# Laying s by pixel quadrant: a 1x1-convolution and projection kernel with 16 small moves a step and outputs from four 32-row tiles

### Which function is being tuned?

```python
residual = _bn_lrelu(_conv1x1(x, w0, b0), g0, be0, m0, v0)        # C -> K
out = _bn_lrelu(_conv1x1(residual, w1, b1), g1, be1, m1, v1)      # K -> K
out = _bn_lrelu(_conv1x1(out, w2, b2), g2, be2, m2, v2)
sub = out + residual                                              # "s"
Vt = sub.reshape(b_, K, hw)
Vt = Vt / (L1_EPS + jnp.sum(jnp.abs(Vt), axis=2, keepdims=True))
mat_inv = jnp.linalg.inv(jnp.einsum('bkn,bjn->bkj', Vt, Vt))
proj = jnp.einsum('bkj,bjn->bkn', mat_inv, Vt)
pf = jnp.einsum('bkn,bcn->bkc', proj, xf)
out = jnp.einsum('bkn,bkc->bcn', Vt, pf)
```

### What does the change do?

- s, r_quad and o2 lie with one pixel quadrant on each 32 partitions, the 64 channels in two halves of 32 side by side. The third convolution writes 32-row pieces, ScalarE takes it in two operations a step, and the absolute sums too.
- r, which the first convolution makes in the old layout, is copied from partition to partition by 16 DMAs of 32 KB a step, issued by SyncE between the loads of x.
- VectorE turns s from SBUF to SBUF; TensorE's turn and the copy out of PSUM are gone.
- An output is now two times four products of 32 rows, one for each quadrant, into four banks, and the two halves of the channels add up there. It fills two of the three bank pairs.
- The store buffers are laid over x and the turned tiles: two of 4 MB instead of three of 1 MB. The first is stored in two parts, the others whole, by four DMAs each.
- The steps of the inverse that go between the layouts (the sums of |s|, the scales, the last product) take a few more small operations.

```diff
-    X_SLOTS, OUT_SLOTS = 3, 3
-    STORES = HALVES * T
-    GROUPS = CT * STORES
+    NARROW = CH // QUADS
+    X_SLOTS, OUT_SLOTS = 3, 2
...
+        r = sb("r", [P, 2, QUADS, HALF])
+        r_quad = sb("r_quad", [P, 2, HALVES, CH])
+        o1 = sb("o1", [P, HALVES, QUADS, NARROW])
+        o2 = sb("o2", [P, HALVES, CH])
+        s_all = sb("s_all", [P, T, HALVES, CH])
+        abs_out = sb("abs_out", [P, CH], BF16)
+        l1_parts = sb("l1_parts", [P, HALVES, T])
...
+        out_s = [xs[:, 1:3].rearrange("p s ct k n -> p (s ct k n)"),
+                 turned[:].rearrange("p s m g -> p (s m g)")[:, 0:QUADS * HALVES * CT * CH]]
+        out_s = [o.rearrange("p (i h ct n) -> p i h ct n", i=QUADS, h=HALVES, ct=CT) for o in out_s]
...
+        def bank_pair(half):
+            return (out_ps, conv_ps[:, 0:2], conv_ps[:, 2:4])[half % PAIRS]
+        def out_place(half):
+            t, ct, u = half // 2 // CT, half // 2 % CT, half % 2
+            return out_s[t // HALVES % OUT_SLOTS][:, 2 * u:2 * u + 2, t % HALVES, ct]
+        def stored_until(f):
+            return 16 * QUADS * (len(range(f % OUT_SLOTS, f + 1, OUT_SLOTS)) + (f % OUT_SLOTS == 0))
+        def place_free(eng, half):
+            f = half // 2 // CT // HALVES
+            if f == 0:
+                eng.wait_ge(xt_ready, PIECES * (T - 1))
+            elif f == 1:
+                eng.wait_ge(gram_done, T)
+            else:
+                eng.wait_ge(out_stored[f % OUT_SLOTS], stored_until(f - OUT_SLOTS))
...
+            def move_r(t):
+                sp.wait_ge(r_ready, t + 1)
+                wait(sp, s_ready, t - 1)
+                for c in range(HALVES):
+                    for kh in range(HALVES):
+                        here = slice((c * HALVES + kh) * SIDE, (c * HALVES + kh + 1) * SIDE)
+                        for i in range(QUADS):
+                            sp.dma_start(r_quad[i * SIDE:(i + 1) * SIDE, t % 2, kh, c * HALF:(c + 1) * HALF],
+                                         r[here, t % 2, i]).then_inc(r_moved[t % 2], 16)
+            def taken(half):
+                for last in (half - 1, half):
+                    sp.wait_ge(out_evac[taken_by(last)], taken_until(last))
+            def store(f):
+                b, first = f * HALVES // STEPS, f * HALVES % STEPS // HALVES * QUADS
+                if f == 0:
+                    for h in range(HALVES):
+                        taken(2 * CT * (h + 1) - 1)
+                        for i in range(QUADS):
+                            sp.dma_start(out_steps[b, first + i, :, h].rearrange("p ct n -> p (ct n)"),
+                                         out_s[0][:, i, h].rearrange("p ct n -> p (ct n)")
+                                         ).then_inc(out_stored[0], 16)
+                    return
+                taken(2 * CT * HALVES * (f + 1) - 1)
+                for i in range(QUADS):
+                    sp.dma_start(out_steps[b, first + i].rearrange("p h ct n -> p (h ct n)"),
+                                 out_s[f % OUT_SLOTS][:, i].rearrange("p h ct n -> p (h ct n)")
+                                 ).then_inc(out_stored[f % OUT_SLOTS], 16)
...
-            for t in range(1, T):
+            for t in range(1, X_SLOTS):
                 load_x(t)
-            for j in range(STORES):
-                store(j)
+            for t in range(T):
+                if X_SLOTS <= t + 2 < T:
+                    load_x(t + 2)
+                move_r(t)
+            for f in range(SETS):
+                store(f)
...
                 mm.then_inc(conv1_done, 1)
             def conv2(t):
                 pe.wait_ge(o1_ready, t + 1)
                 if t + 1 < T:
                     pe.wait_ge(r_ready, t + 2)
...
+                for kh in range(HALVES):
+                    for h in range(HALVES):
+                        own = slice(h * K, (h + 1) * K)
+                        for i in range(QUADS):
+                            mm = nc.tensor.matmul(
+                                conv_ps[i * SIDE:(i + 1) * SIDE, 2 + h, kh * HALF:(kh + 1) * HALF],
+                                w12[own, 1, kh * SIDE:(kh + 1) * SIDE], o1[own, :, i], start=True, stop=True)
                 mm.then_inc(conv2_done, 1)
...
+            def output(n, kh):
+                t, ct = n // CT, n % CT
+                b = t // STEPS
+                if kh == 0:
+                    if n % (CT * STEPS) == 0:
+                        pe.wait_ge(proj_ready, HALVES * (b + 1))
+                    for half in (2 * n, 2 * n + 1):
+                        if half >= PAIRS:
+                            pe.wait_ge(out_evac[taken_by(half - PAIRS)], taken_until(half - PAIRS))
+                for i in range(QUADS):
+                    own = slice(i * SIDE, (i + 1) * SIDE)
+                    mm = nc.tensor.matmul(bank_pair(2 * n + i // 2)[:, i % 2, :],
+                                          proj[own, b, kh, ct * P:(ct + 1) * P], s_all[own, t, kh],
+                                          start=(kh == 0), stop=(kh == HALVES - 1))
+                if kh == HALVES - 1:
+                    mm.then_inc(out_ready, 1)
...
-                if last is not None:
-                    turn_s(last)
...
-            output(0)
+            pe.wait_ge(o2_ready, HALVES * T)
+            output(0, 0)
+            output(0, 1)
             for n in range(len(INVERSE)):
                 inverse(1, n)
-                output(n + 1)
-            for n in range(GAP, GROUPS):
-                output(n)
+                output(1 + n // 2, n % 2)
+            for n in range(CT + len(INVERSE), 2 * GROUPS):
+                output(n // 2, n % 2)
...
-                wait(act, s_ready, t - 1)
-                nc.scalar.activation(
-                    r[:, t % 2].rearrange("p (m i a) -> p i m a", i=QUADS, a=SIDE),
-                    conv_ps[:, :, 0:HALF].rearrange("p i (m a) -> p i m a", a=SIDE), ACT.Prelu,
-                    bias=bn_bias[:, 0:1], scale=bn_scale[:, 0:1], alpha=SLOPE).then_inc(r_ready, 1)
+                wait(act, r_moved[t % 2], MOVES * (t // 2))
+                nc.scalar.activation(r[:, t % 2], conv_ps[:, :, 0:HALF], ACT.Prelu, bias=bn[:, 1, 0:1],
+                                     scale=bn[:, 0, 0:1], alpha=SLOPE).then_inc(r_ready, 1)
...
-                nc.scalar.activation(o2[:], conv_ps[:, 2:4, :].rearrange("p c n -> p (c n)"), ACT.Prelu,
-                                     bias=bn_bias[:, 2:3], scale=bn_scale[:, 2:3], alpha=SLOPE
-                                     ).then_inc(o2_ready, 1)
+                for kh in range(HALVES):
+                    nc.scalar.activation(
+                        o2[:, kh].rearrange("p (c h n) -> p h c n", c=HALVES, h=HALVES),
+                        conv_ps[:, 2:4, kh * HALF:(kh + 1) * HALF].rearrange("p h (c n) -> p h c n", c=HALVES),
+                        ACT.Prelu, bias=bn_quad[:, kh, 1:2], scale=bn_quad[:, kh, 0:1], alpha=SLOPE
+                        ).then_inc(o2_ready, 1)
...
+            def evac_output(half):
+                act.wait_ge(out_ready, half // 2 + 1)
+                place_free(act, half)
+                nc.scalar.activation(out_place(half), bank_pair(half)[:], ACT.Copy).then_inc(out_evac["act"], 1)
...
-                nc.vector.tensor_tensor(s_all[:, t], r[:, t % 2], o2[:], ALU.add).then_inc(s_ready, 1)
...
+                dve.wait_ge(o2_ready, HALVES * (t + 1))
+                dve.wait_ge(r_moved[t % 2], MOVES * (t // 2 + 1))
+                nc.vector.tensor_tensor(s_all[:, t], r_quad[:, t % 2], o2[:], ALU.add).then_inc(s_ready, 1)
+            def turn_s(t):
+                dve.wait_ge(s_ready, t + 1)
+                wait(dve, gram_done, t - 1)
+                nc.vector.transpose(
+                    turned[:, t % 2, :, C:GW].rearrange("p m (kh k) -> p kh m k", k=SIDE),
+                    s_all[:, t].rearrange("p kh (m a) -> p kh m a", a=SIDE)).then_inc(s_turned, 1)
...
```

More of the change, by code:

```diff
@@ L42 @@
 PER_TURN = 5
+STEPS_IN_ORDER = 9
 PIECES = 4
@@ L45 @@
 LOADS = 16 * SPACED
-GAP = len(INVERSE) + 1
+MOVES = 16 * HALVES * HALVES * QUADS
 PAIRS = 3
@@ L57, in projection_kernel @@
     T = B * STEPS
-    X_SLOTS, OUT_SLOTS = 3, 3
-    STORES = HALVES * T
-    GROUPS = CT * STORES
+    NARROW = CH // QUADS
+    X_SLOTS, OUT_SLOTS = 3, 2
+    SETS = T // HALVES
+    GROUPS = CT * T
     INVERSE_TURN = STEPS + 2
@@ L76, in projection_kernel @@
         vecs = sb("vecs", [P, 5, 3])
-        bn_scale = sb("bn_scale", [P, 3])
-        bn_bias = sb("bn_bias", [P, 3])
+        bn = sb("bn", [P, 2, 3])
+        bn_quad = sb("bn_quad", [P, HALVES, 2])
         bn_tmp = sb("bn_tmp", [P, 2, 3])
@@ L84, in projection_kernel @@
         turned = sb("turned", [P, 2, CHUNKS, GW])
[L85 to L92, removed]
+        r = sb("r", [P, 2, QUADS, HALF])
[5 more added lines that the diff above has]
+        l1_parts = sb("l1_parts", [P, HALVES, T])
+        gram_s = sb("gram_s", [P, GW])
+        l1_s = sb("l1_s", [P, HALVES, 2])
```

(119 more changed lines are left out.)

55 lines of the change are left out of this document (12 added, 43 removed).

### Where does the old version spend its time?

One profiled execution on the slowest core, in us unless ns is written; L12 is line 12 of the kernel. 1 busy time (PEld: TensorE's weight loads), 2 busy tenths in 40 slices (PEclk: granted clock), 3 DMA queues, 4 the chain that ended last, 5 costly groups with the idle time before them and its releaser, 6 DMA issues.

```text
span 311.3 us, 7484 instructions; the slowest of 8 cores (306.2 to 311.3 us)
## 1 busy us (share of the span) xinstructions
PE 259.6 (83%) x3372; PEld 135.1 (43%) x3372; DVE 161.9 (52%) x237; ACT 122.2 (39%) x128; POOL 2.7 (1%) x10
## 2 busy tenths in 40 slices
PE   0366996999999999999999999999998966667560
PEld 0233662654654664664664765443333222212210
DVE  0351753745746755877876858754332234343431
ACT  0134343443344245145244343507756543332321
POOL 0100000000000000000000000000000000000000
PEclk9999999999999999999999999999999999999995
DMA  5999175555665673453662700005999999999995
GB/s 143 320 307 310 47 208 173 165 153 184 208 211 158 179 261 111 173 188 106 251 198 82 266 2 2 1 2 223 349 348 358 345 340 353 349 349 357 356 353 236
DMA packets 22543, 67.92 MB, mean 218 GB/s; under 512 B 1776, under 2 KB 1904, under 8 KB 18416
## 3 DMA queue, kind: packets, MB, share of 16 engines
q1 hardware_dynamic: 22016, 67.12, 64.5%
q10 hardware_dynamic: 496, 0.34, 0.4%
HBM read 33.89 MB, written 33.55 MB: 217 GB/s over the span
## 4 chain that ended last, share of the span: by engine, by line
PE 64%; DMA 22%; DVE 6%; ACT 3%; issue 2%; ACTq 1%; SPq 0%; DVEq 0%
PE gram_ps L290 23%; DMA out_steps<-out_s 19%; PE conv_ps L246 18%; PE out_ps L275 5%; PE conv_ps L267 5%; PE conv_ps L257 4%; PE conv_ps L339 3%; DMA w0T<-w_t 3%; DVE out_s L500 2%; ACT out_s L430 2%; PE out_ps L339 2%; PE inv_ps L310 1%; DVE turned L480 1%; DVE turned L491 1%; ACT r L402 1%
## 5 line engine op out<-in xcount | busy, mean ns | idle before, releaser
L290 PE MATMUL gram_ps<-turned 128*64 128x320 f32 x512 | 78.9, 438 | 3.7 <-DVE turned L480 2.4
L480 DVE STREAM_TRANSPOSE turned<-xs 128x1024 f32<-128x1024 f32 x64 | 75.3, 1217 | 4.1 <-DMA xs<-x_steps 4.1
L246 PE MATMUL conv_ps<-xs,w0T 32*64 32x256 f32 x2048 | 61.3, 386 | 14.1 <-DMA w0T<-w_t 12.7
L246 PEld LDWEIGHTS conv_ps<-xs,w0T 32*64 32x64 f32 x2048 | 47.3, 135 | 24.1 <-issue 15.0
L339 PE MATMUL conv_ps<-s_all,proj 64*128 64x512 f32 x168 | 45.2, 627 | 13.9 <-ACT out_s L430 13.7
L290 PEld LDWEIGHTS gram_ps<-turned 128*64 128x64 f32 x512 | 35.9, 137 | 38.1 <-issue 13.9
L402 ACT ACTIVATE r<-conv_ps,bn_bias,bn_scale 128x1024 f32<-128x1024 f32 x16 | 19.3, 1205 | 73.5 <-PE conv_ps L246 73.5
L430 ACT ACTIVATE out_s<-conv_ps 128x1024 f32<-128x1024 f32 x30 | 30.5, 1023 | 33.1 <-DMA out_steps<-out_s 24.6
L487 DVE TENSOR_TENSOR s_all<-r,o 128x1024 f32<-128x1024 f32 x16 | 19.5, 1221 | 34.9 <-ACT o L416 34.9
L416 ACT ACTIVATE o<-conv_ps,bn_bias,bn_scale 128x1024 f32<-128x1024 f32 x16 | 19.3, 1205 | 38.7 <-PE conv_ps L267 38.7
L491 DVE COPY turned<-out_ps 128x1024 f32<-128x1024 f32 x16 | 19.6, 1224 | 19.7 <-PE out_ps L275 19.7
(11 more groups left out here) (62 smaller groups left out, 99.0 us busy)
## 6 DMA issues: line engine op xcount, KB each, us to landing
xs<-x_steps SPq DMA_DIRECT2D x64, 512.0 KB, 7.6
out_steps<-out_s SPq DMA_DIRECT2D x32, 1024.0 KB, 7.6
w0T<-w_t ACTq DMA_DIRECT2D x4, 64.0 KB, 8.1
w<-w_t ACTq DMA_DIRECT2D x2, 32.0 KB, 7.1
vecs<-vec_cols ACTq DMA_DIRECT2D x1, 7.5 KB, 6.9
```

The source lines that it names most:

```text
L246: mm = nc.tensor.matmul(conv_ps[c * K:(c + 1) * K, i, 0:HALF], w0T[own, k, ct], xs[own, t % X_SLOTS, ct, k, c * HALF:(c + 1) * HALF], star ...
L290: mm = nc.tensor.matmul(gram_ps[c * K:(c + 1) * K, 0:GW], turned[:, t % 2, c * PER_HALF + q, C:GW], turned[:, t % 2, c * PER_HALF + q, :], ...
L480: nc.vector.transpose(turned[:, t % 2, own, 0:C].rearrange("p m (j b) -> p m j b", b=SIDE), xs[:, t % X_SLOTS].rearrange("p ct k (m a) -> ...
```

### How fast was the old version?

| | before |
|---|---|
| median of 3 runs | 313.88 us (313.75 to 315.09) |
| profiled execution, its own time | 313.11 us |
| span of its slowest core (core 2) | 311.3 us |
| spans of the 8 cores | 306.2 to 311.3 us |
| mean granted TensorE clock | 0.987 to 0.991 |
| busy: TensorE, VectorE, ScalarE | 259.6, 161.9, 122.2 us |
| the 64 loads of x / the 32 stores | 512 KB each / 1024 KB each |
| HBM read, written | 33.89 MB, 33.55 MB |

### What was expected?

TensorE bounds the kernel up to the last Gram product, the stores from the first store on; 311.3 - 16.4 + 16.6, some 2 us for the time and as much for late moves and drains: 316 us, range 306 to 330.

### Faster or slower?

The edit cost 19.4% of the run time.

| | before | after |
|---|---|---|
| median of four executions | 313.88 us (313.75 to 315.09) | 375.97 us (373.69 to 387.24) |
| median of those that are compared | 313.88 us (four) | 374.64 us (three, 373.69 to 377.29) |
| profiled execution, its own time | 313.11 us | 373.69 us |
| span of its slowest core | 311.3 us | 371.9 us |
| mean granted TensorE clock of the cores | 0.987 to 0.991 | 0.918 to 0.959 |

The changed kernel is slower: ratio 1.194 (95% interval 1.186 to 1.203). On the slowest core the part up to the first output product grew by 38.3 us and the part behind it by 22.3 us; together that is the 60.6 us of the spans.

A forecast was written before the change was run, and what follows sets the result against it.

The forecast's parts named there:

- the price of an issue: SyncE's store and load queue: 0.37 to 0.47 us for each issue of the 16 added moves a turn.
- they just fit: SyncE's queue: 16 moves and four loads fill 7.4 to 9.4 us of a turn of some 10.1 us.
- moves of 0.7 us an issue: Counter-case on the store and load queue: the queue becomes the bound, over 340 us; no chance of its own given.
- TensorE's relief: Front: turning s leaves TensorE, some 1.03 us net sixteen times; last Gram product near 192.5 us instead of 208.87.
- the output stage: After the last Gram product: filling two of three bank pairs starves the stores; 118 to 120 us instead of 102.4.
- VectorE stays off the path: Front: VectorE swaps its copy for a transpose of the same size, so it does not bound the turn.

### Why was the prediction wrong?

**The main cause.** The kernel became 61 us slower (374.6 us, the median of the three executions that are compared, instead of 313.9), and two thirds of that come from issuing 16 more DMAs a step from one queue. The issue of a move holds SyncE's queue for 0.591 us in the median and 0.70 in the mean, with the gap to the next, so 16 moves and 4 loads fill 13.0 us and more a step, 14.1 in the mean, longer than the 11.1 us that TensorE needed for a turn before. With 4 moves of the same bytes instead of 16 the kernel took 332.4 us (two executions), 42.2 us less. With the output stage alone put back in its old form it took 353.7 us (one execution), 21.0 us less; this is the second cause. With both it took 309.1 us (one execution), and with no moves at all and the old output stage 304.7.

**Where it failed: the price of an issue.** The forecast priced a move at 0.37 to 0.47 us, from the issues of the loads, and so had moves and loads fill 7.4 to 9.4 us of a turn of 10.1: "they just fit". The moves' own issues have a median of 0.591 us, some are over 1 us, a move takes 0.70 us of the queue in the mean, and a step 14.1 us. The forecast did name this danger, as moves of 0.7 us an issue that would make the queue the bound and the time over 340 us, and that is what came; but it put it outside its range. The error was to take for safe a resource that was reckoned at 73 to 93% full with the price of another kind of transfer. The rows of before held a warning: issues as long as 3.1 us stood in the same line as the 0.47. That it is the count and not the data is shown by 16 moves of one eighth of the bytes: 0.591 us an issue and 376.7 us (one execution). That it is the one queue and not the way across partitions is shown by the same 16 moves with 6 of them issued by ScalarE: on the four cores whose clock was 0.95 to 0.98 the part up to the first output product ended at 205.6 to 212.0 us, where the changed kernel's eight cores had 237.7 to 247.2. Why some issues last over 1 us stays open.

**Also mis-sized: what TensorE's relief is worth.** The forecast took sixteen times 1.03 us, 16.4 in all. With no moves and the old output stage the part up to the first output product ended at 200.2 us instead of 208.9: 8.7 us. A turn in which nothing waits fell from 11.14 to 10.29 us (the third convolution in 32 records costs 0.1 us more), and one with the inverse, where it was compared, by only 0.39 us (11.87 to 11.48), as a wait of 0.56 us for VectorE came up in it. One of those turns took 14.9 us where none took more than 12.7 before; it holds a wait of 1.9 us that the profile gives no releaser for, and the granted clock was 0.83 in the 10 us around it. Why it is there was not settled.

**Right in kind, some 5 us short: the output stage.** The forecast had an output wait for the emptying of the one before, since it fills two of three bank pairs: 3.6 us a MB beside the inverse and 3.1 after it, the first store after 7.7 us, 118 to 120 us in all. Measured were 3.71 and 3.22 us, 7.7 us and 124.7 us. The old output stage on the new front took 101.8 us, so the 22 us belong to this form. The second set of 4 MB was issued 33.1 us after the first output product where the forecast had 29: two of the outputs before it took 5.2 and 5.3 us, as TensorE's granted clock was 0.50 from 257 to 262.5 us. In the kernel with four moves the clock was 1.00 at this place, and the set was issued after 30.5 us. The last four sets came 12.7 us apart in the mean instead of 12, since 4 MB at 3.22 us are 12.9: the outputs set the pace there and not the stores. That the last 4 MB start only when they are whole was counted, and its 12 us were measured.

**Right: VectorE stays off the path.** It is busy 160.8 us instead of 161.9. Of its 85.0 us of idle time before the add of s, 69.9 are the wait for the moves, which is the queue's doing and not its own. Only with the moves gone does it come onto the path, by the 0.56 us a turn told above.

### What carries over to other kernels?

A queue that issues DMAs is an engine with a busy time: count its instructions per step, price each by the same kind of transfer, and compare the sum with the turn; many small transfers cost by number, and bytes cut to an eighth changed nothing. When the reckoned share is as high as the 73 to 93% here, take the issue onto a second engine or merge the transfers first. When one product fills most of the rotating buffers, the engine that fills and the one that empties take turns, and their times add instead of overlapping.

### What was not expected of the hardware?

- Issuing a 32-partition move within SBUF held the queue 0.591 us (median) for 32 KB as for 4 KB, and a 128-partition one of 128 KB 0.614 us, while a 1 MB store of before took 0.332 us (median of 32) and a load of 512 KB 0.471. In these rows the length of an issue follows neither the bytes nor the partitions; what it follows was not tried.
- Stores that come in bursts ran at 404 to 424 GB/s in their full slices of 2.8 us, those of before without a break at some 350. The Trainium skill, "DMA: Bandwidth & Descriptors", section "Where 436 GB/s comes from", gives about 358 GB/s for a core's share of HBM and 435 as the ceiling of the ports; the unbroken stores agree with the first, the bursts go beyond it and stay under the second. That the other core of the pair paused at those times would explain it; no run here shows that.
